# A decoder layer on one core: cross softmax's sum split between two engines, epsilon on ScalarE, setup and orders rearranged

### What is the reference?

```python
x = x + self_attention(layernorm(x))            # 16 heads of 64, rotary q and k, causal mask, softmax
x = x + cross_attention(layernorm(x), ctx, ctx) # 16 heads of 8, softmax over 64 keys, biases
x = x + clip((layernorm(x) @ sign(w).T) * scale + bias, -100, 100)
```

### Which lines change?

VectorE summed the 64 exponentials of a head in the cross softmax; now GpSimd adds the upper 32 keys to the lower 32, and VectorE sums 32. The epsilon of the three layer norms is added by ScalarE instead of GpSimd. The setup work stands in the steps where it is first used, and engines no longer wait for all constants ahead of the first steps; the first weight loaded is w_q, and the constants' loads are issued without waiting for the weights. The order of each engine's blocks, the stages of the tiles (last stage 9, not 10) and the order and sharing of the psum slots are new.

```diff
-    LAST_STAGE = 10
+    LAST_STAGE = 9
...
+        chalf = sb("chalf", [P, H, SEQ // 2])
...
-        in_slot0 = [(7, a_cpT), (7, a_coT), (3, d_sub)]
-        in_slot1 = [(3, a_v), (2, d_q), (4, a_pT), (4, a_oT)]
-        in_slot2 = [(2, d_k), (5, d_csub)]
-        in_bank0 = [(9, a_x2T), (5, d_x1), (9, a_f), (5, a_x1T), (5, a_cq)]
-        in_bank1 = [(2, a_xT), (5, a_ck), (6, a_cv), (7, d_x2)]
+        in_slot0 = [(2, d_sub), (5, a_cpT), (0, d_q)]
+        in_slot1 = [(3, a_pT), (3, a_oT), (1, a_v), (5, a_coT)]
+        in_slot2 = [(1, d_k), (4, d_csub)]
+        in_bank0 = [(5, a_cv), (0, a_xT), (7, a_x2T), (3, d_x1), (7, a_f)]
+        in_bank1 = [(4, a_x1T), (4, a_cq), (6, d_x2), (3, a_ck)]
...
             # SyncE, head
-            sp.dma_start(w_qk[1][:], w_k).then_inc(w_in[1], 16)
+            sp.dma_start(w_qk[0][:], w_q).then_inc(w_in[0], 16)
...
-            step(Step(-1))
-            for i in range(3):
-                sp.wait_ge(w_in[i], 16)
             for dst, src in rest_loads:
                 sp.dma_start(dst, src).then_inc(rest_in, 16)
-            step(Step(0))
-            run(sp, step)
+            run(sp, step, 0)
...
             # ScalarE, three times (k = 0, 1, 2)
+                    act.wait_ge(d_mv[1], t5.n + 1)
+                    nc.scalar.activation(veps[1][:], mv[1][:, 1:2], ACT.Identity, bias=eps[:]).then_inc(a_ve[1], 1)
...
-            step(Step(0))
-            act.wait_ge(rest_in, ALL_REST)
             run(act, step)
...
             # VectorE
-                    dve.wait_ge(a_cexp, t7.n + 1)
-                    reduce(csum[:], cexps[:], AX_X, ALU.add).then_inc(d_csum, 1)
+                    dve.wait_ge(g_chalf, t6.n + 1)
+                    reduce(csum[:], chalf[:], AX_X, ALU.add).then_inc(d_csum, 1)
...
-            step(Step(0))
-            dve.wait_ge(rest_in, ALL_REST)
...
             run(dve, step)
...
             # GpSimd
-            def root(t, k):
-                tt(veps[k][:], mv[k][:, 1:2], eps[:], ALU.add).then_inc(g_veps[k], 1)
-                pool.wait_ge(g_veps[k], t.n + 1)
-                tt(rstd[k][:], veps[k][:], neg_half[:], ALU.pow).then_inc(g_rstd[k], 1)
...
+                    pool.wait_ge(a_cexp, t6.n + 1)
+                    tt(chalf[:], cexps[:, :, 0:SEQ // 2], cexps[:, :, SEQ // 2:SEQ], ALU.add).then_inc(g_chalf, 1)
...
+                    pool.wait_ge(a_ve[1], t5.n + 1)
+                    tt(rstd[1][:], veps[1][:], neg_half[:], ALU.pow).then_inc(g_rstd[1], 1)
```

More of the change, by code:

```diff
@@ L160, in decoder_layer @@
         t_x2T, t_ffn = map(sem, ["t_x2T", "t_ffn"])
+        a_ve = [sem(f"a_ve{i}") for i in range(3)]
         a_nb = [sem(f"a_nb{i}") for i in range(3)]
@@ L207, in tile, with run @@
                 return Tile(self.base, self.off + 1 - stage)
-        def run(eng, body):
-            for s in range(1, LOOP_FROM):
+        def run(eng, body, first=-1):
+            for s in range(first, LOOP_FROM):
                 body(Step(s))
@@ L289, in step @@
                 tx = Tile(s.base, s.off + 2)
[L290 to L294, removed]
-                    sp.sem_inc(s_to_c)
[L296 to L301, removed]
+                t1, t2, t3, t8 = (s.tile(stage) for stage in (1, 2, 3, 8))
@@ new lines, in step @@
+                if tx.exists():
+                    if not tx.looped:
+                        if tx.exists(2):
+                            sp.wait_ge(a_xn[0], tx.n - 1)
+                    sp.dma_start(x_in[tx.par][:], x[bass.ds(tx.n * P, P), :]).then_inc(x_loaded[tx.par], 16)
+                if t1.exists():
+                    sp.wait_ge(d_qsin, t1.n + 1)
+                    if not t1.looped:
+                        if t1.exists(1):
+                            sp.wait_ge(g_q, t1.n)
+                    sp.sem_inc(s_to_q)
+                    swap(q_swap, q_sin, q_swapped)
@@ new lines, in step @@
+                if t3.exists():
+                    if t3.exists(2):
+                        sp.wait_ge(t_cv, t3.n - 1)
+                    sp.sem_inc(s_to_c)
+                    sp.dma_start(ctxT[t3.par][:], ctx_t[:, bass.ds(t3.n * P, P)]).then_inc(ctx_loaded[t3.par], 16)
+                if t2.exists():
+                    sp.dma_start(x_res[t2.par][:], x[bass.ds(t2.n * P, P), :]).then_inc(res_loaded[t2.par], 16)
+                if t1.exists():
+                    sp.wait_ge(d_ksin, t1.n + 1)
+                    if not t1.looped:
+                        if t1.exists(1):
+                            sp.wait_ge(g_k, t1.n)
@@ L410, in step @@
             def step(s):
[L411 to L428, removed]
+                t0, t1, t2, t3, t4, t5, t6, t7 = (s.tile(stage) for stage in (0, 1, 2, 3, 4, 5, 6, 7))
+                if t1.exists():
+                    if not t1.looped:
+                        pe.wait_ge(*read_out(in_slot2, K, s))
+                    if not t1.exists(1):
+                        pe.wait_ge(w_in[1], 16)
+                    projection_t(k_psum, w_qk[1], xnT[t1.par]).then_inc(t_k, 1)
@@ new lines, in step @@
+                if t4.exists():
+                    if not t4.looped:
+                        pe.wait_ge(*read_out(in_bank1, X1_T, s))
+                    pe.wait_ge(a_xn[1], t4.n + 1)
+                    transpose(x1_psum[:, 0:P], x1n[:], ident[:]).then_inc(t_x1T, 1)
+                if t3.exists():
+                    pe.wait_ge(*read_out(in_slot1, PROBS_T, s))
+                    pe.wait_ge(g_probs, t3.n + 1)
+                    transposes(probs_t_psum, probs[:].rearrange("p h k -> p (h k)")).then_inc(t_pT, 1)
@@ L493, in step @@
[L493 to L503 removed]
+                        pe.wait_ge(g_k, t2.n + 1)
@@ L518, in _ @@
-            pe.wait_ge(rope_loaded, 4 * 16)
-            for table in range(2):
-                last = transpose(bank[0][:, table * SEQ:(table + 1) * SEQ],
-                                 rope_raw[:, table, :, :].rearrange("p a d -> p (a d)"), ident[0:SEQ, 0:SEQ])
-            last.then_inc(rope_turned, 1)
-            step(Step(-1))
-            step(Step(0))
+                if t3.exists():
+                    if not t3.looped:
+                        pe.wait_ge(*read_out(in_slot1, ATTEND, s))
+                    pe.wait_ge(a_pT, t3.n + 1)
+                    pe.sem_inc(t_to_o)
+                    attend(t3).then_inc(t_o, 1)
@@ new lines, in step @@
+                if t4.exists():
+                    pe.wait_ge(*read_out(in_slot2, C_SCORES, s))
+                    pe.wait_ge(a_cq, t4.n + 1)
+                    cross_scores().then_inc(t_cs, 1)
+                if t0.exists():
+                    if not t0.looped:
+                        pe.wait_ge(*read_out(in_bank0, X_T, s))
+                        pe.wait_ge(a_xn[0], t0.n + 1)
+                    transpose(x_psum[:, 0:P], xn[:], ident[:]).then_inc(t_xT, 1)
+                    if not t0.exists(1):
+                        pe.wait_ge(rope_loaded, 4 * 16)
+                        for table in range(2):
+                            last = transpose(bank[1][:, table * SEQ:(table + 1) * SEQ],
+                                             rope_raw[:, table, :, :].rearrange("p a d -> p (a d)"), ident[0:SEQ, 0:SEQ])
+                        last.then_inc(rope_turned, 1)
@@ new lines, in step @@
+                if t6.exists():
+                    if not t6.looped:
+                        pe.wait_ge(*read_out(in_bank1, C_OUT, s))
+                        pe.wait_ge(a_coT, t6.n + 1)
+                    mm(c_out_psum[:, 0:D], coT[:], cwo[:], start=True, stop=True).then_inc(t_cout, 1)
+                if t1.exists():
+                    pe.wait_ge(*read_out(in_slot1, V, s))
+                    pe.wait_ge(g_xlo, t1.n + 1)
+                    if not t1.exists(1):
+                        pe.wait_ge(dve_setup, 1)
+                    projection(v_psum, t1).then_inc(t_v, 1)
@@ new lines, in step @@
+                if t3.exists():
+                    pe.wait_ge(*read_out(in_bank0, OUT, s))
+                    if not t3.exists(1):
+                        pe.wait_ge(rest_in, ALL_REST)
+                    if not t3.looped:
+                        pe.wait_ge(a_oT, t3.n + 1)
+                    out_proj(t3).then_inc(t_out, 1)
+                if t3.exists():
+                    pe.wait_ge(*read_out(in_bank1, C_K, s))
+                    if not t3.exists(1):
+                        pe.wait_ge(rest_in, ALL_REST)
+                    pe.wait_ge(ctx_loaded[t3.par], t3.landed)
+                    mm(c_k_psum[:, 0:P], cwk[:], ctxT[t3.par][:], start=True, stop=True).then_inc(t_ck, 1)
@@ new lines, in step @@
+                if t0.exists():
+                    pe.wait_ge(*read_out(in_slot0, Q, s))
+                    if not t0.looped:
+                        pe.wait_ge(a_xT, t0.n + 1)
+                    if not t0.exists(1):
+                        pe.wait_ge(w_in[0], 16)
+                    projection_t(q_psum, w_qk[0], xnT[t0.par]).then_inc(t_q, 1)
+                if t7.exists():
```

(154 more changed lines are left out.)

428 lines of the change are left out of this document (124 added, 304 removed).

### Where does the old version spend its time?

The page is one execution under the profiler, slowest core; times in us unless marked ns, Lnnn a source line. Parts: engine busy times, 40 slices in busy tenths (PEclk is TensorE's granted clock), DMA queues, the critical chain, the costliest instruction groups (busy, mean ns, idle before and its releaser), DMA issues.

```text
span 986.0 us, 45696 instructions
## 1 busy us (share of the span) xinstructions
PE 936.9 (95%) x18882; PEld 846.4 (86%) x18882; DVE 879.4 (89%) x1476; ACT 715.2 (73%) x1542; POOL 805.6 (82%) x967
## 2 busy tenths in 40 slices
PE   1799999999999999999999999999999999999975
PEld 1788888899899899989989998999999899989863
DVE  1789999989999999999999999999999999999862
ACT  2167777778778777877787787778778777877773
POOL 1567888888898889888888988898898889888764
PEclk9899999999999999999999999999999999999996
DMA  3444334334333433443343334334343433433300
GB/s 121 102 100 101 88 82 99 88 80 101 89 92 86 106 81 86 100 95 89 82 106 82 90 94 100 86 80 106 85 93 88 106 80 84 102 93 88 86 16 15
DMA packets 64403, 87.45 MB, mean 89 GB/s; under 512 B 13536, under 2 KB 47456, under 8 KB 64352
## 3 DMA queue, kind: packets, MB, share of 16 engines
q1 hardware_dynamic: 64352, 86.73, 37.2%
HBM read 15.37 MB, written 4.19 MB: 20 GB/s over the span
## 4 chain that ended last, share of the span: by engine, by line
PE 90%; DMA 2%; SPq 2%; POOL 2%; issue 2%; ACT 1%; DVE 1%; POOLq 0%; ACTq 0%; DVEq 0%
PE slot L342 23%; PE bank L383 11%; PE slot L407 11%; PE slot L391 6%; PE slot L376 6%; PE slot L367 6%; PE slot L400 5%; PE slot L348 3%; PE slot L349 3%; PE slot L350 3%; PE bank L476 3%; PE slot L357 2%; PE bank L416 2%; PE bank L434 2%; PE bank L465 1%
## 5 line engine op out<-in xcount | busy, mean ns | idle before, releaser
L342 PE MATMUL slot<-xnT,w_qk 128*128 128x128 f32 x2048 | 243.7, 278 | 3.6 <-ACT v L584 3.1
L342 PEld LDWEIGHTS slot<-xnT,w_qk 128*128 128x128 f32 x2048 | 238.1, 195 | 4.8 <-ACT v L584 3.9
L823 POOL TENSOR_TENSOR cprobs<-cexps,cinv 128x1024 f32<-128x1024 f32 x64 | 121.8, 1903 | 68.5 <-DVE cinv L660 65.1
L781 POOL TENSOR_TENSOR qT<-q_cos,q_swap 128x1024 f32<-128x1024 f32 x64 | 152.0, 2376 | 9.5 <-DMA q_swap<-q_sin 7.3
L798 POOL TENSOR_TENSOR kT<-k_cos,k_swap 128x1024 f32<-128x1024 f32 x64 | 151.7, 2371 | 0.7 <-DMA k_swap<-k_sin 0.7
L787 POOL TENSOR_TENSOR probs<-exps,pinv 128x1024 f32<-128x1024 f32 x64 | 122.1, 1907 | 12.7 <-DVE pinv L690 12.7
L383 PE MATMUL bank<-wo,oT 128*128 128x128 f32 x1024 | 124.8, 275 | 0.0
L383 PEld LDWEIGHTS bank<-wo,oT 128*128 128x128 f32 x1024 | 119.4, 192 | 0.0
L771 POOL TENSOR_TENSOR rstd<-veps,neg_half 128x1 f32<-128x1 f32 x192 | 105.6, 550 | 15.0
L594 ACT ACTIVATE ck_j<-bank,cbk_j,jmask 128x128 f32<-128x128 f32 x256 | 97.0, 467 | 0.0
L570 ACT COPY oT<-slot 128x1024 f32<-128x1024 f32 x64 | 64.9, 1014 | 34.2 <-PE slot L376 34.2
(11 more groups left out here) (92 smaller groups left out, 2287.3 us busy)
## 6 DMA issues: line engine op xcount, KB each, us to landing
q_swap<-q_sin SPq DMA_DIRECT2D x256, 128.0 KB, 2.4
k_swap<-k_sin SPq DMA_DIRECT2D x256, 128.0 KB, 2.3
x_in<-in_x SPq DMA_DIRECT2D x64, 64.0 KB, 1.7
x_res<-in_x SPq DMA_DIRECT2D x64, 64.0 KB, 1.9
ctxT<-in_ctx_t SPq DMA_DIRECT2D x64, 64.0 KB, 1.8
out_y<-y SPq DMA_DIRECT2D x64, 64.0 KB, 1.8
w_qk<-in_w_k SPq DMA_DIRECT2D x1, 512.0 KB, 3.9
w_qk<-in_w_q SPq DMA_DIRECT2D x1, 512.0 KB, 3.8
```

What stands on the lines that cost most here:

```text
L342: last = mm(cols, w[:, pair * P:(pair + 1) * P], xT[:], start=True, stop=True)
L781: tt(qT[:], q_cos[:], q_swap[:], ALU.add).then_inc(g_q, 1)
L823: tt(cprobs[:], cexps[:], for_heads(cinv, SEQ), ALU.mult).then_inc(g_cprobs, 1)
```

### How fast was the old version?

| what | value |
|---|---|
| time, median of 3 runs | 988.21 us (988.15 to 988.46) |
| profiled execution | 987.84 us, span 986.0 us |
| busy TensorE / VectorE / GpSimd / ScalarE | 936.9 / 879.4 / 805.6 / 715.2 us |
| epsilon addition on GpSimd (L769) | 192 times 191 ns |
| power of -0.5 on GpSimd (L771) | 192 times 550 ns |
| q_swap transfers, issue to landing | 2.4 us |
| TensorE busy in 0 to 10, 10 to 20, 20 to 30 us | 0.45, 0.00, 8.40 us |
| TensorE busy in 970 to 986 us | 6.60 us |

### What was predicted before the run?

The prediction took TensorE to bound the kernel wherever the pipeline is full. From 988.2 us it took 10 for the head and added 0.7 for the tail, giving about 978.5 us, range 971 to 988.

### Did it help?

Run time went up by 0.54%.

The changed kernel took 993.02 us (median of 6 runs) against 988.18 us for the kernel before (median of 6). The ratio is 1.0054, 95% interval 1.0029 to 1.0079: slower, by half a per cent, where faster was forecast. Single executions lie between 989.73 and 995.89 us, before between 985.45 and 989.95. The spans of the profiled executions are 990.5 and 986.0 us.

A forecast was written before the change was run, and what follows sets the result against it.

The forecast's parts named there:

- TensorE bounds the full pipeline, so only the head and the tail can gain: Full pipeline: TensorE is always busy, its operations unchanged, period 14.33 us per tile; gains only ahead of and after it.
- Its counter-case: Full step: psum slot 0, shared by three engines, adds a 0.25 us wait per period, about 994 us; slower given 0.13.
- The moved work is off the path: Per tile: VectorE 13.7 to 13.1 us, GpSimd 12.6 to 13.2, ScalarE 11.1 to about 11.8, all under 14.33.
- The head gains 12 us, taken as 10: Before the full pipeline: first projection near 8 us, first scores near 25, 12 us earlier; 10 taken for latency chains.
- The tail grows by 0.7 us: Last tile's chain: one more hop, the half-sum, adds 0.7 us; new orders may be worth 2 us either way.

### Why was the prediction wrong?

The forecast was 978.5 us, 10 us faster; the kernel took 993.0 us, 4.8 us slower (ratio 1.0054, interval 1.0029 to 1.0079). The forecast's own terms, 988.2 - 10 + 0.7, add up to 978.9.

**Main cause.** The split of the cross softmax's key sum, forecast as off the path, costs the most: with the whole sum put back on VectorE, and only the waits written out that the half addition had stood in for, the kernel took 985.7 us, 7.4 less, and faster than the kernel before (0.9976, 0.9963 to 0.9988). That is its price in the new order of work; in the old order the split was not run. The second loss is the place of TensorE's loop branch. With TensorE's loop begun at another point of the same cyclic order, so that its branch lies between cross scores and the transpose of xn and no longer ahead of the K projection, the kernel took 990.1 us. With both edits it took 980.4 us (0.9928, 0.9912 to 0.9944).

In what follows a tile's mark is the start of its score products on TensorE, a step is the distance between two tiles' marks, the lead is the time by which a kernel's mark comes earlier than in the kernel before, the filling steps are those up to tile 13, and the tail is what follows the last mark. All are read from one profiled execution of each kernel.

**TensorE bounds the full pipeline, so only the head and the tail can gain: right before, not kept after.** Before, a step was 14.32 us. After, steps alternate between 14.31 and 14.50 us, and the changed kernel loses 3.5 us on the kernel before over tiles 13 to 61. The forecast took TensorE's operations as unchanged and did not ask where its loop begins. Its counter-case was a new wait in the full step, priced at 0.25 us in each step, by the sharing of a psum slot, and came to 994 us. There is one of 0.19 us in every second step, but it is no slot wait: it is the loop's branch, which used to lie ahead of a transpose behind the cross scores, where TensorE's weight load stood still for 0.38 us in any case. That 994 lies so near the measured 993.0 is chance. With the branch back at such a place the full steps were 14.30 to 14.34 us again but for one of 14.52. The Trainium skill, page "TensorEngine Tiling (Array Packing)", section "Key Properties", says that a change of tiling mode drains TensorE; the trace agrees at one change of mode, with that gap where the 32-row tiles of the cross scores give way to 128-row ones, in each of 41 or 42 steps from 300 to 900 us; where the 64-row tiles of cross attend give way to the 128-row K projection it shows none in the steps without the branch (at 402.02 and 430.85 us). The page "Advanced Engine Details and Errata" of the Trainium skill, section "Control Flow Timing", has about 108 ns for a compare-and-branch and 51 for a plain branch; the trace shows 0.15 to 0.20 us of idle TensorE at the branch, in those passes in which it lists a gap, and steps 0.19 us longer.

**"The moved work is off the path", as every engine's work per tile stays under 14.33 us: the step that failed.** The sum over engines was right: VectorE went from 95.3 to 91.2 us of 100 and GpSimd from 87.6 to 91.8, both under TensorE. But busy shares of full steps say nothing of order in the filling steps. The half addition takes 1.27 us, as forecast (1.2), but it stands behind kT (the addition that finishes the rotary k, and waits for the transfers that swap k's halves) in GpSimd's queue, and the short sum stands ahead of q_sin (the product that q's swap waits for) in VectorE's. That closes a ring: q_sin, q swap, k swap, kT, half addition, sum, next q_sin. One turn of it was 15.7 us long where TensorE needs 14.32. VectorE idled 20.9 us ahead of the sum over the run (0.4 before). The lead was 7.6 us at the first scores and 5.1 at tile 13; with the whole sum it was 10.2 at tile 13. The engines did not slow each other down: kT takes 2.37 us before and after.

**The head gains 12 us, taken as 10: it gained 7.6.** The direction and mechanism held. The first projection was forecast near 8 us and ran at 12.07; the first scores were forecast near 25 and ran at 28.90. Terms were left out. VectorE's new order takes the next tile's statistics ahead of its work on the present one, so each tile waits for the next tile's input. The second input stood behind the weights in the transfers, and the first tile's mean behind it; the third stood behind the constants and held up the first q_sin, the fourth stood behind the swaps and held up the second tile's q_sin and q_cos:

```profile
3.14 0.18 DVE L738 BATCH_NORM_AGGREGATE mv<-stats 128x2 f32<-128x6 f32 x1
...
8.65 0.29 DVE L714 BATCH_NORM_STATS2 stats<-x_in 128x6 f32<-128x128 f32 x1 [5.32 <-DMA x_in<-in_x]
8.86 0.14 DVE L716 TENSOR_REDUCE nmean<-mv 128x1 f32<-128x1 f32 x1
...
15.80 0.29 DVE L714 BATCH_NORM_STATS2 stats<-x_in 128x6 f32<-128x128 f32 x1 [4.47 <-DMA x_in<-in_x]
...
25.71 0.29 DVE L714 BATCH_NORM_STATS2 stats<-x_in 128x6 f32<-128x128 f32 x1 [3.47 <-DMA x_in<-in_x]
```

ScalarE added another microsecond ahead of the first projection, as the second tile's epsilon addition stands ahead of the copy that the projection reads: with epsilon back on GpSimd the projection ran at 11.08, but the first scores still at 28.96.

And kT was ready at 27.87, but the first scores share a psum slot with Q of the second tile, and began when q_cos had read that out (idle time and releaser in brackets). So the shared slot did cost something, about 1 us once, in the head:

```profile
27.54 1.22 DVE L646 TENSOR_TENSOR q_cos<-slot,rope_c 128x1024 f32<-128x1024 f32 x1
28.90 0.64 PE L352 MATMUL slot<-mask_bf,ident_bf 64*64 64x512 bf16 x4 [3.57 <-DVE q_cos L646]
```

**The tail grows by 0.7 us: it grew by 4.6.** From the last scores to the end the changed kernel takes 50.8 us, before 46.3. The half addition's part was about right: with the whole sum the tail is 50.1. Epsilon is no part of it (50.7 with epsilon back on GpSimd), nor is the place of TensorE's loop branch (51.2 with it moved). What is left is the new order of the last steps. By the two traces the last self transposes fall 0.8 us further from the last scores, the last cross scores 1.9 us further behind these, and the last cross transposes 1.7 us further behind those. The last of these stretches, from the exponentials on, in the changed kernel and in the kernel before:

```profile
970.88 1.06 ACT L625 ACTIVATE cexps<-cshifted 128x1024 f32<-128x1024 f32 x1
972.02 1.26 POOL L788 TENSOR_TENSOR chalf<-cexps 128x512 f32<-128x512 f32 x1 [2.72 <-ACT cexps L625]
973.31 0.69 DVE L729 TENSOR_REDUCE csum<-chalf 128x16 f32<-128x512 f32 x1 [2.70 <-POOL chalf L788]
974.03 0.25 DVE L759 RECIPROCAL cinv<-csum 128x16 f32<-128x16 f32 x1
974.37 1.90 POOL L806 TENSOR_TENSOR cprobs<-cexps,cinv 128x1024 f32<-128x1024 f32 x1 [0.16 <-DVE cinv L759]
```

```profile
967.23 1.06 ACT L599 ACTIVATE cexps<-cshifted 128x1024 f32<-128x1024 f32 x1
968.32 1.22 DVE L751 TENSOR_REDUCE csum<-cexps 128x16 f32<-128x1024 f32 x1 [0.41 <-ACT cexps L599]
969.57 0.25 DVE L660 RECIPROCAL cinv<-csum 128x16 f32<-128x16 f32 x1
970.02 1.90 POOL L823 TENSOR_TENSOR cprobs<-cexps,cinv 128x1024 f32<-128x1024 f32 x1
```

From the last cross scores to cprobs that is 9.1 us (965.31 to 974.37), where it was 7.4 (962.67 to 970.02). About 1.0 us of the difference lies ahead of the exponentials, which start 5.6 us after the cross scores and started 4.6 us after them, as ScalarE first copies another tile's cross transposes, which began 0.5 us later and took 1.92 us here and 1.34 before. The other 0.7 us lies behind them and is the price of the split that the forecast gave: half addition and short sum take 1.95 us where the whole sum took 1.22, and cprobs starts when the reciprocal behind them is there. Part of the tail is also the clock. Before, TensorE's granted clock was 1.00 and then 0.83 of full speed (third figure from the right):

```profile
950.00:960.00 10.00, 8.62 (x188) 7.35 (x188) 4.76 (x13) 7.47 (x17) 4.31 (x8) 1.00 0.06 16
960.00:970.00 10.00, 6.85 (x102) 4.69 (x101) 5.83 (x10) 6.18 (x17) 5.83 (x11) 0.83 0.03 8
```

In the changed kernel it was 0.83 and 0.69 in the same stretches. TensorE had stood idle for 1.44 us just ahead of 950.30, waiting for a bank that ScalarE had yet to read, where it had stood idle for 0.88 us in the kernel before. The eight self transposes of the last tile took 1.80 us and not 0.90 (in the chain of work that ended last), twice as long, which is the step from the 2.4 GHz level to 1.2. With them, the cross query product (0.77 us and 0.46) and the cross transposes above, about 1.8 us of the 4.6 would be the clock's, an estimate from these rows. Which change of order causes the rest was not settled: putting the cross key product and its four copies on ScalarE earlier in the last steps, the suspect, lengthened the tail to 56.4 us, and so ruled that remedy out.

**The rest of the loss,** 1.5 us from tile 61 to the last scores, was in no term of the forecast. In the first step behind the loop TensorE has a gap of 1.57 us ahead of the cross scores (at 913.78 us), for which the profile shows no releaser, and the step takes 15.96 us. It goes with the place of the loop's branch: of the nine changed kernels run, all six with the branch ahead of the K projection have such a gap there, of 0.98 to 1.57 us, and the three with the branch moved have none. In two of these the step takes 14.31 and 14.32 us, and 14.70 in the third, as all its steps do. Moving the branch alone still gained only 0.3 us from tile 61 to the last scores, as the next step grew from 13.76 to 15.08 us; with the whole sum as well it gained 1.5. What fills the gap stays open; the kernel before has one of 1.10 us, at 929.11, between the marks of tiles 62 and 63.

### What carries over to other kernels?

A load that is moved to an engine with spare time also moves into that engine's order. Before calling it off the path, follow the consumer: what stands ahead of the new producer in its queue, and what stands behind the consumer in its own. Here a sum shorter by 0.5 us waited 2.25 us in one filling step, as its new producer stood behind an operation that waited for an unrelated transfer. In an engine that is busy all the time, try the loop's branch where the engine has a gap anyway; and a gain in the first steps counts only as far as the filling steps keep it, so follow one mark per tile through the whole run.

### What was not expected of the hardware?

The loop's branch costs TensorE 0.19 us per pass of two steps when it lies between cross attend and the K projection, and nothing measurable (14.32 us for both steps) when it lies where the weight load stands still for 0.39 us. The gap of 1.57 us in the first step behind the loop came and went with it. From tile 13 to the last scores the place of a branch was worth 4.7 us of 986, and 6.5 with the whole sum on VectorE.

By the medians the two undone losses gained more together (12.6 us) than singly (2.9 and 7.4). Of the 2.3 us more, 1.2 lie between tile 61 and the last scores (1.5 us gained there and not 0.3). The lead at tile 13 was also larger, 12.4 us with both and 10.2 with the whole sum alone; why was not looked into, and one profiled execution of each does not show it to be more than chance.
